# Moving the batch job inside a cycle of an attention kernel: from behind the first score to behind the first group of value products

**Profiler page.** How to read it: one execution, slowest core, us unless ns; L and a number is a source line. 1 busy time by engine, 2 the same in 40 slices (tenths; PEclk the granted TensorE clock), 3 DMA queues, 4 the chain that set the end, 5 groups by cost and what they waited for, 6 DMA issues and landing times.

```text
span 3955.7 us, 109509 instructions
## 1 busy us (share of the span) xinstructions
PE 3841.9 (97%) x42800; PEld 2427.5 (61%) x42801; DVE 2960.4 (75%) x3826; ACT 2767.2 (70%) x5702; POOL 1058.3 (27%) x1794
## 2 busy tenths in 40 slices
PE   6999999999999999999999999999999999999998
PEld 4555555665665655657875656555656655557854
DVE  7888888888888878885048888888888888882075
ACT  2677777777777777775257777777777777774265
POOL 4111112221222234442024333333343332120021
PEclk8999999999999999999999999999999999999999
DMA  5332233324333343345653334334333334336622
GB/s 157 77 80 81 61 92 89 79 78 94 81 83 89 84 112 103 85 111 171 218 143 97 97 99 94 97 104 104 96 101 91 96 79 100 70 91 197 206 70 81
DMA packets 277172, 409.02 MB, mean 103 GB/s; under 512 B 65066, under 2 KB 191474, under 8 KB 263794
## 3 DMA queue, kind: packets, MB, share of 16 engines
q1 hardware_dynamic: 273582, 393.62, 37.4%
q0 software_dynamic: 3072, 8.39, 0.8%
HBM read 265.87 MB, written 123.31 MB: 98 GB/s over the span
## 4 chain that ended last, share of the span: by engine, by line
PE 88%; DVE 5%; ACT 3%; issue 2%; POOL 0%; DMA 0%; ACTq 0%; SPq 0%; DVEq 0%; POOLq 0%
PE ps_acc L1229 26%; PE ps_r L1168 19%; PE ps_p L1198 17%; PE ps_p L1350 5%; PE ps_r L1362 5%; ACT probs L1049 3%; PE ps_r L1290 3%; DVE part_max L1557 3%; PE ps_r L1173 2%; PE ps_r L1275 2%; PE ps_p L1192 2%; PE ps_r L1276 1%; PE ps_r L1277 1%; PE ps_r L1285 1%; PE ps_p L1205 1%
## 5 line engine op out<-in xcount | busy, mean ns | idle before, releaser
L1557 DVE TENSOR_REDUCE part_max<-ps_p 128x2 f32<-128x1024 f32 (+3 forms) x2560 | 2620.8, 1061 | 555.9 <-PE ps_p L1198 368.5
L1049 ACT ACTIVATE probs<-ps_r 128x512 f32<-128x512 f32 (+1 forms) x4608 | 2334.3, 575 | 672.0 <-PE ps_r L1168 413.5
L1168 PE MATMUL ps_r<-q_stack,k_stack 54*128 54x512 f32 (+3 forms) x5120 | 1375.3, 391 | 30.0 <-ACT probs L1049 28.6
L1198 PE MATMUL ps_p<-k_stack,q_stack 52*128 52x512 f32 (+3 forms) x5120 | 1247.9, 428 | 38.0 <-DVE part_max L1557 26.0
L1229 PE MATMUL ps_acc<-probs,v_head 128*17 128x256 f32 x19456 | 1141.7, 360 | 1.8 <-ACT probs L1049 1.6
L1168 PEld LDWEIGHTS ps_r<-q_stack,k_stack 54*128 54x128 f32 x5120 | 732.3, 186 | 256.7 <-ACT probs L1049 217.8
L1229 PEld LDWEIGHTS ps_acc<-probs,v_head 128*17 128x17 f32 x19456 | 488.3, 97 | 466.3 <-issue 219.3
L1198 PEld LDWEIGHTS ps_p<-k_stack,q_stack 52*128 52x128 f32 x5120 | 557.6, 186 | 306.7 <-DVE part_max L1557 158.4
L1173 PE MATMUL ps_r<-id,mk 64*128 64x64 bf16 x3598 | 284.1, 194 | 0.0
L1662 DVE COPY xf<-ps_r 128x256 f32<-128x256 f32 x52 | 22.1, 425 | 349.1 <-PE ps_r L1362 349.1
L1113 ACT ACTIVATE hid_f<-ps_p 128x256 f32<-128x256 f32 (+1 forms) x240 | 85.4, 356 | 254.4 <-PE ps_p L1350 254.3
(11 more groups left out here) (177 smaller groups left out, 3175.6 us busy)
## 6 DMA issues: line engine op xcount, KB each, us to landing
q_stack<-parts SPq DMA_DIRECT2D x378, 128.0 KB
k_stack<-parts SPq DMA_DIRECT2D x378, 128.0 KB
parts<-pa SPq DMA_DIRECT2D x128, 256.0 KB
parts<-pb SPq DMA_DIRECT2D x128, 256.0 KB
probs<-w_dram SPq DMA_DIRECT2D x30, 1024.0 KB, 5.8
o_sums<-acc_sb SPq DMA_DIRECT2D x1008, 17.0 KB
swp<-tmp SPq DMA_DIRECT2D x128, 128.0 KB
bk<-recips SPq DMA_DIRECT2D x58, 256.0 KB
```

The source lines that it names most:

```text
L1049: act.activation(probs[:, at % PBUF, u, 0:w], block_bank(g, n, u)[:, 0:w], ACT.Exp)\
L1168: mm = pe.matmul(bank[:, col:col + QW - q0], ks[s][r, kb * P:(kb + 1) * P], qs[s][r, qt * QW + q0:(qt + 1) * QW], start=fresh, stop=True, ...
L1198: mm[u] = pe.matmul(banks[:, u, col:col + w], qs[s][r, qb * P:(qb + 1) * P], ks[s][r, kc * QW:kc * QW + w], start=fresh, stop=True, skip_g ...
L1557: mm = dve.tensor_reduce(part_max[:, :, qb, kc], ps_p[:, p1_banks(g, n), col:col + w], AX_X, ALU.max)
```

**Starting point.**

| | before |
| --- | --- |
| median of 3 runs | 3968.0 us (3964.9 to 3971.83) |
| the profiled execution's own time | 3957.51 us |
| its span in the profile | 3955.7 us |
| mean granted TensorE clock | 0.994 |
| TensorE matmuls (PE) busy | 3841.9 us (97%) |
| TensorE weight loads (PEld) busy | 2427.5 us (61%) |
| VectorE (DVE) busy | 2960.4 us (75%) |
| ScalarE (ACT) busy | 2767.2 us (70%) |
| GpSimd (POOL) busy | 1058.3 us (27%) |
| share of the chain that ended last | PE 88%, DVE 5%, ACT 3% |

**Reference program.**

```python
x = x + attn_a(layernorm(x))   # causal, with a bias by distance
x = x + ffn(layernorm(x))      # 8 experts, top 2, on 1024 tokens
x = x + attn_b(layernorm(x))   # causal, with rotary positions
x = x + ffn(layernorm(x))

# one attention
scores = einsum('bhqd,bhkd->bhqk', q, k) / sqrt(16) + bias_or_mask
attn   = softmax(scores, axis=-1)
out    = einsum('bhqk,bhkd->bhqd', attn, v)
y      = einsum('bld,ed->ble', out.reshape(b, l, 256), Wo) + bo
```

**Patch.** In cycles that hold a job, TensorE issues the job behind the first group of value products, ahead of unit n+3, and no longer between the first score and unit n+1. ScalarE empties the job's bank behind the fourth exponential and the evacuation that belongs to the first group of value products, and no longer behind the first exponential. The ring's order follows: the job takes its bank behind four scores of the cycle instead of behind one. Cycles without a job in the ring keep their order on TensorE.

```diff
@@ ring_uses
             heads = [("s", g, n + i, u) for i in range(CYCLE) for u in range(2)]
-            seq += heads[:1] + [j for j in JOBS[g][n] if j[0] in RING_JOBS] + heads[1:]
+            seq += heads[:4] + [j for j in JOBS[g][n] if j[0] in RING_JOBS] + heads[4:]
@@ ScalarE
                     exp_block(g, n, 0)
-                    for j in JOBS[g][n]:
-                        job(*j)
                     exp_block(g, n, 1)
                     exp_block(g, n + 1, 0)
                     if has_job(g, n):
                         exp_block(g, n + 1, 1)
                         value_evac(g, n // 2)
+                        for j in JOBS[g][n]:
+                            job(*j)
                     else:
```

**After the run.** New time over old: 1.1164, so slower.

The changed kernel takes 4430.3 us (median of 8 runs, 4419.94 to 4443.86), the kernel before 3971.4 us in the same measurement: a ratio of 1.1164, 95% interval 1.1145 to 1.1184. The change costs about 460 us; 345 us were predicted.

A forecast was written before the change was run, and what follows sets the result against it. TensorE was taken as the bound, with unit n+2 held until VectorE has reduced unit n. Losses of 242 us (unmasked cycles) and 103 us (masked diagonal) sum to 345 us, giving 4315 us, range 4210 to 4400.

The forecast's parts named there:

- A job hides VectorE's reduction before the change: Between units n and n+2: the old job just fills VectorE's reduction of unit n; moving its 0.91 us out saves nothing there.
- What a cycle loses: Per cycle with a job: 0.91 us lost in five of nine cycles (unmasked), 0.46 us in four of nine.
- the sum: All cycles with a job: 242 us from unmasked ones plus 103 us from the others, 345 us in total.
- the four at the masked diagonal: Cycles with shorter reductions ahead of unit n+2: 0.45 of 0.91 us won back, 0.46 us lost; 224 cycles, 103 us.
- Turns of x: 56 of the 504 jobs, estimated at 0.5 us each; 31 of them counted in the unmasked cycles.
- the rival on the other side: Scores and units overlap on opposite array halves if the release were no limit: 75 us won, 3893 us; faster given 0.05.

**Why the direction was right and the size too small.**

**The cause of the measured outcome.** The job of another batch used to hide the time in which VectorE reduces a unit, and at its new place it hides nothing. A unit is a piece of the next group's scores that TensorE computes and VectorE reduces to row maxima; a cycle has four, n to n+3. Two pairs of banks hold the units of scores, so unit n+2 can start only when VectorE has reduced unit n: about 0.9 us until the reduction starts and 1.2 us for it. Before, the job filled that stretch. Behind the value products it does not: TensorE reaches unit n+2 early, waits, and then does the job in full. Averaged over the cycles with a job at full clock, unit n to unit n+2 shrank from 2.34 to 2.10 us, and unit n+2 to unit n+3 grew from 1.77 to 2.71 us. The cycle grew from 5.98 to 6.73 us; 503 such cycles make 377 of the 486 us between the profiled spans. The rest is TensorE's clock, which fell to half more often. That the wait is the limit was tested three ways. With only the units moved apart, the job left where the change put it, the kernel took 4165 us instead of 4430, and the cycle 6.38 us. With the first reduction of each cycle put off by 0.32 us, the cycle grew by 0.29 us. With ScalarE's exponentials cut from 0.60 to 0.38 us (half the columns, the softmax left out), the changed kernel's cycle was only 0.04 us shorter.

**A job hides VectorE's reduction before the change: right.** The prediction said that unit n+2 would still have to wait for the end of the reduction, at the same time as before, and that the job's 0.91 us would be added behind it. In every kind of cycle unit n+2 now starts 0.05 us behind the end of the reduction, and the stretch with the job grew by 0.94 us.

**What a cycle loses: too small by about a tenth in the sum.** The prediction took 0.91 us of loss for five of the nine cycles of a group and 0.46 us for the four at the masked diagonal, where the reductions are shorter. Measured were 0.84 to 1.01 us (mean 0.92) for the five. That the two agree to 0.01 us is partly luck: 0.12 us was gained back ahead of unit n+2, and 0.09 us more was paid ahead of the next cycle. For the four it was 0.54, 0.63, 0.81 and 0.33 us (mean 0.58). The 0.81 is the cycle whose first two units lie ahead of the diagonal: it should have been counted with the five. Turns of x, taken at 0.5 us in the five, cost 0.97 us there. Together the order of work costs 377 to 388 us (the higher figure with the nine kinds of cycle weighted alike) where 345 were predicted.

**The step that failed: the sum held nothing for the clock.** It took every instruction at the speed that it has in the trace of before, where the granted clock is 0.994, and gave no reason why it would stay there. A change that makes TensorE wait some 500 times also changed the clock: the stretches at half clock (1.2 GHz instead of 2.4) grew from 46 to 251 us. What this costs between the two profiled executions can be had in two ways. The cycles touched by it give 109 us, of which about 10 us are there because they are longer kinds of cycle in any case. Between runs of the changed kernel itself, a span of 4441.7 us goes with a clock of 0.972 and one of 4417.3 us with 0.978; that is 249 and 194 us at half clock, so 24 us of time for 55 us, or 0.44 us each, and 205 x 0.44 = 90 us. So the clock costs 90 to 100 us there, and with it the sum would have been near 440 us, about 4410 us. Between the median executions it costs less: their clocks were near 0.991 and 0.975, some 150 us at half clock apart, or an estimated 65 us. With that the sum would have been about 410 us, 4380 us. All but a few of the remaining 49 us are the smaller miss, in what a cycle loses.

The Trainium skill, page "TensorE: Matmul & The Clock Gate", section "HAM oscillation — how this bites in real kernels", prices time at the low clock at (1 - 1.2/2.4) of it. By that rule, the 205 us would cost an estimated 103 us; the runs here show 90 to 100. The next section of that page of the Trainium skill, "A second HAM failure mode: psum-queue depth-cycling", tells of a kernel in which frequent short idle times between groups of matmuls made the clock go up and down. This trace agrees: the wait ahead of one such fall was 0.36 us in the matmul record.

**That the clock follows the waits** is shown by runs that change the waits in both directions. With the wait made 0.32 us longer there were 104 stretches at half clock; with it as it is 52; with one idle matmul in it 37; with two 18; with the units moved apart, so that the wait is gone, 13; in the kernel before 6. With the wait kept and ScalarE's exponentials shortened there were 60. An idle matmul both fills the wait and adds work, and the runs do not part the two. Not shown is why most falls come in two of the nine cycles.

**What the rival on the other side came to.** The prediction named overlap between scores and units on opposite halves of the array as the way to a faster time, if the release of unit n+2 by VectorE were no limit. With that wait gone, the units moved apart, the time was still 193 us over that of before. So a second limit lay under the first, which the prediction did not name. It shows as waits for ScalarE to empty banks of the ring: 494.5 us on the weight loads of the scores in that run, 217.8 us in the kernel before. One reading is that values and job in a row leave ScalarE without a score, and that a ring of three banks lets TensorE put no more ahead of them; ScalarE was idle for 0.91 us on average ahead of the job's bank, where it was 0.14 us before. Another is that the run itself bunched three scores between two units. This stays open. Cutting the exponentials in that order took 163 us away, to 4001 us, and the waits to 272.4 us, so ScalarE's work is part of the limit. But the same cut took 0.3 us from cycles without a job too, and the kernel before was not run with it. In the changed kernel this second limit costs next to nothing of its own, as the first hides it; no order that keeps the job behind the value products and reaches the old time was found here.

**What to carry to other kernels.**

In a queue that is worked through in order, work that needs no other engine's result was worth most here between two instructions of which the second waits for what the first set off. Before moving it, measure from the first one's start to the release of the second: if that does not shrink, what is moved out of the stretch is paid again somewhere else (here 0.94 us where the job went, 0.75 us of it net). Then look for the engine that the new place leaves idle (here ScalarE, ahead of the job's bank), and put the clock into the sum where a change adds hundreds of short waits to TensorE.

**What the runs showed of the hardware that I had not expected.**

Short waits, once in a cycle of about 7 us, went with falls of the granted clock. TensorE was busy 93% of the changed kernel's span, and still 251 us of it ran at half clock. Ahead of 27 of the 52 falls, TensorE's matmul records show no idle time of 0.5 us or more in the length of a cycle before; most of the others followed idle times of 0.5 to 2 us. With idle matmuls of zeros in the wait less of the span ran at half clock (97 us with two of them), though their results are thrown away.
